# A four-layer graph network: the first layer's weighted terms added as one nine-row product per row block

## What was changed

For each pair a column tile of nine values per node is built (the high part of si of both batches, a one, the low parts, and the high parts and the one again), turned by three transposes, and kept as rows (`fac_t`). The other factor, nine rows of 128 columns per batch, comes from one identity product with the bias and one product per batch (`other_factor`), and is split into high and low parts. One single-pass product of nine rows then replaces the two float32 products of each row block (`rank_one`). The products for `mix`, its DVE operations and the load of `g_i` go. `first_hop` runs a pair's first row with all products of the high parts of the values ahead of those of the low parts. GpSimd sums the weighted inputs to one part (first pair) or two instead of four. Rows 0 to 3 end together, after a row 4 that is run in three parts. Heads and the dst row of the pair before come a row sooner, and the masked maxima start in pair 1, with 28 instead of 30 of 64 done before the squares. The loads and the splitting of the fourth layer's weights move towards the end of the third layer.

```diff
-        SQ_MAXIMA = (1, 2, 5, 7, 0, 0, 0, 2, 3, 7, 0, 3, 1, 3, 0, 0)
-        MAXIMA_BEFORE = 4 * NB - 2
+        SQ_MAXIMA = (1, 2, 5, 7, 1, 1, 0, 2, 3, 7, 0, 3, 1, 3, 0, 0)
+        MAXIMA_BEFORE = 4 * NB - 4
...
+        PARTS = (1, 2, 2, 2)
...
-            def input_sums(p):
-
-                b = bank("mix", p)
-                pe.wait_ge(freed["a"], order[place["x", p, S - 1, 1]])
-                for s in range(S):
-                    for half in range(2):
-                        last = nc.tensor.matmul(ring[:, b, s * D:(s + 1) * D],
-                                                x_sum[:, s, half:half + 1].to_broadcast([P, P]), w0[:, 0:D],
-                                                start=(half == 0), stop=(half == 1))
-                ready(last, "mix", p)
+            def turn_factors(p):
+
+                pe.wait_ge(freed["d"], order[place["v", p, S - 1, 2]])
+                if p > 0:
+                    pe.wait_ge(fac_done, p)
+                for g in range(3):
+                    n = min(3, NB - 3 * g) * 32
+                    last = nc.tensor.transpose(att[0:n, 2, g * P:(g + 1) * P],
+                                               fac_plain[:, 3 * g * 32:3 * g * 32 + n], ident[:])
+                last.then_inc(fac_turned, 1)
...
-                    for n in range(4):
+                    for n in range(PARTS[p]):
...
-            def weighted_sums(p):
-                pe.wait_ge(u_copied, p + 1)
+            def other_factor(p):
+
+                pe.wait_ge(bias_made, 1)
+                if p > 0:
+                    pe.wait_ge(rhs_done, p)
+                to = att[0:PLACES, 1, 0:S * D].rearrange("p (s d) -> p s d", s=S)
+                nc.tensor.matmul(to, ident[:, 0:PLACES], bias0[:].unsqueeze(1).broadcast_to([P, S, D]),
+                                 start=True, stop=False, skip_group_check=True)
+                pe.wait_ge(lhs_made, p + 1)
                 for s in range(S):
-                    last = nc.tensor.matmul(att[:, 1, s * D:(s + 1) * D],
-                                            u_sb[:, s:s + 1].to_broadcast([P, P]), w0[:, 0:D], start=True, stop=True)
+                    last = nc.tensor.matmul(to[:, s, :], lhs[:, s, :, :].rearrange("p g c -> p (g c)"), w0[:, 0:D],
+                                            start=False, stop=True, skip_group_check=True)
                 last.then_inc(sum_ready, 1)
 
-            def relation_hop(p, ib):
+            def first_hop(p):
+
+                if p == 0:
+                    pe.wait_ge(freed["d"], order[place["at", 0, 1]])
+                b = bank("row", p, 0)
+                for jb in range(NB):
+                    if jb % 3 == 0:
+                        pe.wait_ge(v_hi_done, p * 2 * 3 + (S - 1) * 3 + jb // 3 + 1)
+                    for n, a in enumerate((at_hi, at_lo)):
+                        nc.tensor.matmul(ring[:, b, 0:S * D], a[:, jb, 0:P],
+                                         v_hi[:, jb, :, :].rearrange("p s d -> p (s d)"),
+                                         start=(jb == 0 and n == 0), stop=False)
+                for jb in range(NB):
+                    if jb % 3 == 0:
+                        pe.wait_ge(freed["d"], order[place["v", p, S - 1, jb // 3]])
+                    nc.tensor.matmul(ring[:, b, 0:S * D], at_hi[:, jb, 0:P],
+                                     v_lo[:, jb, :, :].rearrange("p s d -> p (s d)"), start=False, stop=False)
+
+            def relation_hop(p, ib, blocks=range(NB)):
+
                 if p == 0:
                     pe.wait_ge(freed["d"], order[place["at", ib, 1]])
-                b = bank("row", p, ib)
-                for jb in range(NB):
-                    if ib == 0 and jb % 3 == 0:
-                        pe.wait_ge(freed["d"], order[place["v", p, S - 1, jb // 3]])
+                b = bank("row", p, ib) if 0 in blocks else place["row", p, ib] % RING
+                for jb in blocks:
                     for n, (a, v) in enumerate(((at_hi, v_hi), (at_hi, v_lo), (at_lo, v_hi))):
                         nc.tensor.matmul(ring[:, b, 0:S * D], a[:, jb, ib * P:(ib + 1) * P],
                                          v[:, jb, :, :].rearrange("p s d -> p (s d)"),
                                          start=(jb == 0 and n == 0), stop=False)
 
-            def relation_mix(p, ib):
+            def rank_one(p, ib):
                 b = place["row", p, ib] % RING
                 if ib == 0:
-                    pe.wait_ge(freed["d"], order[place["mix", p]])
-                for s in range(S):
-                    last = nc.tensor.matmul(ring[:, b, s * D:(s + 1) * D], x_t0(p)[:, s, ib * P:(ib + 1) * P],
-                                            mix[:, s, :], start=False, stop=(s == S - 1))
-                ready(last, "row", p, ib)
+                    pe.wait_ge(fac_done, p + 1)
+                    pe.wait_ge(rhs_done, p + 1)
+                rows = slice(32 * (ib % 3), 32 * (ib % 3) + RANKS)
+                ready(nc.tensor.matmul(ring[:, b, 0:S * D], fac_t[rows, ib // 3, :], rhs_r[rows, :],
+                                       start=False, stop=True), "row", p, ib)
...
+            first_hop(0)
+            turn_factors(0)
+            relation_hop(0, 1)
+            weighted_inputs(0)
+            relation_hop(0, 2)
+            other_factor(0)
+            relation_hop(0, 3)
+            for ib in range(4):
+                rank_one(0, ib)
...
             for p in range(1, PAIRS):
                 values(p)
-                input_sums(p)
                 if p > 1:
                     turn_dst(S * p - S - 1)
-                for ib in range(0, 6, 2):
+                first_hop(p)
+                for ib in range(1, 4):
                     relation_hop(p, ib)
-                    relation_hop(p, ib + 1)
-                    if ib == 2:
-                        weighted_inputs(p)
-                    relation_mix(p, ib)
-                    relation_mix(p, ib + 1)
-                    if ib == 2:
-                        weighted_sums(p)
+                turn_factors(p)
+                relation_hop(p, 4, range(3))
+                weighted_inputs(p)
+                other_factor(p)
+                relation_hop(p, 4, range(3, NB - 1))
+                for ib in range(4):
+                    rank_one(p, ib)
+                relation_hop(p, 4, range(NB - 1, NB))
+                rank_one(p, 4)
                 if p == PAIRS - 1:
                     turn_shift(1)
                 turn(p - 1, 0)
-                relation_hop(p, 6)
-                relation_mix(p, 6)
+                relation_hop(p, 5)
+                rank_one(p, 5)
                 if p == 1:
                     pe.wait_ge(wsd_done, 1)
                 heads(p - 1, 0)
+                relation_hop(p, 6)
+                rank_one(p, 6)
+                turn_dst(S * p - S)
                 if p + 1 < PAIRS:
                     transposes_x(p + 1, 0)
+                else:
+                    turn(p - 1, 1)
                 relation_hop(p, 7)
-                relation_mix(p, 7)
-                turn_dst(S * p - S)
-                turn(p - 1, 1)
+                rank_one(p, 7)
                 if p + 1 < PAIRS:
+                    turn(p - 1, 1)
                     transposes_x(p + 1, 1)
                 heads(p - 1, 1)
                 if p > 1:
...
+                nc.scalar.activation(lhs_rows[:, s, :, :, s], x_sum[:, s, 0:1].unsqueeze(1).broadcast_to([P, 3, 3]),
+                                     ACT.Identity, bias=x_sum[:, s, 1:2]).then_inc(lhs_begun, 1)
...
             def value_high(p, batches=range(S)):
+                if p > 0:
+                    act.wait_ge(fac_turned, p)
+                else:
+                    act.wait_ge(prepared, 1)
                 for s in batches:
                     for g, (b0, n) in enumerate(GROUPS):
                         u = place["v", p, s, g]
                         act.wait_ge(unit_ready, u + 1)
+                        nc.scalar.activation(fac_nr[:, b0:b0 + n, s:s + 7:6],
+                                             v_view(u % RING, n)[:, :, D:D + 1].broadcast_to([P, n, 2]), ACT.Copy)
                         nc.scalar.activation(v_hi[:, b0:b0 + n, s, :], v_view(u % RING, n)[:, :, 0:D], ACT.Copy,
                                              scale=w_r[:, 0:1]).then_inc(v_hi_done, 1)
 
...
+            def copy_factors(p):
+                act.wait_ge(fac_turned, p + 1)
+                nc.scalar.activation(fac_t[:, 0:2, :], att[0:PLACES, 2, 0:2 * P].rearrange("p (g c) -> p g c", g=2), ACT.Copy)
+                nc.scalar.activation(fac_t[0:64, 2, :], att[0:64, 2, 2 * P:3 * P], ACT.Copy).then_inc(fac_done, 1)
+
+            def rhs_high(p):
+                act.wait_ge(sum_ready, p + 1)
+                nc.scalar.activation(rhs_r, att[0:PLACES, 1, 0:S * D], ACT.Copy).then_inc(rhs_hi_done, 1)
...
-                        nc.vector.tensor_copy(s_j[:, b0:b0 + n, s, :], src[:, :, D + 1:D + 2]).then_inc(freed["d"], 1)
```

(216 more changed lines are left out.)

73 lines of the change are left out of this document (49 added, 24 removed).

## What the kernel has to compute

```python
w_j, w_i, w_r = g_w[:d], g_w[d:2 * d], g_w[2 * d]
sj = inputs @ w_j
si = inputs @ w_i
res = si[:, :, None] + sj[:, None, :] + relation[None] * w_r + g_b
agg = jnp.einsum('bij,bjd->bid', res, inputs)
return agg @ weight + bias
```

## The kernel as it stood

| what | before |
|---|---|
| time, median of 3 | 862.85 us (862.5 to 863.75) |
| the profiled execution: its time, and its span in the trace | 862.41 us, 860.3 us |
| TensorE busy | 845.1 us (98%) |
| VectorE, ScalarE, GpSimd busy | 556.9, 287.4, 178.1 us |
| granted TensorE clock, mean | 0.997 |
| chain that ended last | PE 75%, DVE 14%, DMA 5%, ACT 3% |

### Its profile

The page is one execution under the profiler, slowest core; times in us unless marked ns, Lnnn a source line. Parts: engine busy times, 40 slices in busy tenths (PEclk is TensorE's granted clock), DMA queues, the critical chain, the costliest instruction groups (busy, mean ns, idle before and its releaser), DMA issues.

```text
span 860.3 us, 14993 instructions
## 1 busy us (share of the span) xinstructions
PE 845.1 (98%) x6131; PEld 792.9 (92%) x6131; DVE 556.9 (65%) x1374; ACT 287.4 (33%) x588; POOL 178.1 (21%) x238
## 2 busy tenths in 40 slices
PE   8999999999999999999999999999999999999996
PEld 7999999989888899999999999999988888888885
DVE  4577588998899976787678768551433244335555
ACT  5152625264262352425452544342123133210000
POOL 4144425141242530231023102210110000002222
PEclk9999999999999999999999999999999999999998
DMA  7533324055666795200210000000940000490123
GB/s 267 137 136 129 118 98 149 26 216 177 228 238 243 238 310 166 69 8 1 75 50 26 1 1 2 1 2 1 288 105 1 1 1 1 129 248 15 33 66 98
DMA packets 80595, 88.09 MB, mean 102 GB/s; under 512 B 3760, under 2 KB 68336, under 8 KB 79504
## 3 DMA queue, kind: packets, MB, share of 16 engines
q1 hardware_dynamic: 70144, 53.32, 21.0%
q0 software_dynamic: 9664, 33.69, 11.1%
q10 hardware_dynamic: 720, 0.13, 0.1%
HBM read 54.53 MB, written 32.60 MB: 101 GB/s over the span
## 4 chain that ended last, share of the span: by engine, by line
PE 75%; DVE 14%; DMA 5%; ACT 3%; issue 1%; POOL 1%; SPq 0%; POOLq 0%; DVEq 0%; ACTq 0%
PE ring L749 16%; PE att L698 11%; PE ring L773 10%; PE ring L810 9%; PE ring L647 9%; PE ring L712 5%; PE ring L718 3%; DVE r_plain L1338 3%; DVE r_plain L1335 3%; DVE unwanted_plain L1316 2%; PE ring L785 2%; PE ring L796 2%; PE ring L674 2%; PE ring L656 1%; ACT r_plain L1038 1%
## 5 line engine op out<-in xcount | busy, mean ns | idle before, releaser
L749 PE MATMUL ring<-r,at_hi 128*128 128x256 f32 x1024 | 191.8, 288 | 0.0
L749 PEld LDWEIGHTS ring<-r,at_hi 128*128 128x128 f32 x1024 | 159.0, 192 | 0.0
L749 PE MATMUL ring<-r,at_lo 128*128 128x256 f32 x512 | 144.9, 283 | 0.0
L698 PE MATMUL att<-h_ext_plain,r_plain 128*128 128x129 f32 x1024 | 122.4, 276 | 1.7 <-ACT r_plain L1038 1.3
L698 PEld LDWEIGHTS att<-h_ext_plain,r_plain 128*128 128x128 f32 x1024 | 118.3, 192 | 3.5 <-ACT r_plain L1038 3.1
L1038 ACT ACTIVATE r_plain<-r_plain,e_d 128x1024 f32<-128x1024 f32 x64 | 73.4, 1150 | 101.1 <-DVE r_plain L1338 101.1
L749 PEld LDWEIGHTS ring<-r,at_lo 128*128 128x128 f32 x512 | 97.9, 191 | 0.0
L647 PE MATMUL ring<-r,at_hi 128*128 128x256 f32 x512 | 94.4, 286 | 0.5 <-DVE xq L1297 0.3
L1616 POOL TENSOR_TENSOR neg_m<-mv,minus_t 128x8 f32<-128x8 f32 x24 | 13.0, 540 | 359.6 <-DVE mv L1365 170.4
L1316 DVE CUSTOM_DVE_ANT_0 unwanted_plain<-r_plain 128x1024 bf16<-128x1024 bf16 x64 | 84.1, 1315 | 1.4
L773 PE MATMUL ring<-at_hi,r 128*128 128x512 f32 x256 | 82.2, 395 | 0.4
(11 more groups left out here) (152 smaller groups left out, 1446.2 us busy)
## 6 DMA issues: line engine op xcount, KB each, us to landing
r_plain<-shift_row SPq DMA_DIRECT2D x8, 1024.0 KB, 5.3
plain_kept<-r POOLq DMA_DIRECT2D x16, 512.0 KB, 5.0
square_kept<-r POOLq DMA_DIRECT2D x32, 256.0 KB, 4.0
r_plain<-in_adj_dram SPq DMA_DIRECT2D x8, 512.0 KB, 8.9
transposed_kept<-at_hi POOLq DMA_DIRECT2D x8, 512.0 KB, 4.3
transposed_kept<-at_lo POOLq DMA_DIRECT2D x8, 512.0 KB, 4.9
r_plain<-dst_row SPq DMA_DIRECT2D x8, 512.0 KB, 4.1
r_plain<-in_adj_dram POOLq DMA_DIRECT2D x8, 512.0 KB, 5.0
```

What stands on the lines that cost most here:

```text
L698: last = nc.tensor.matmul(att[:, k0, k * (D + 1):(k + 1) * (D + 1)], pt(g)[:, (b0 + k) * P:(b0 + k + 1) * P], h_ext[:, b % S, jb, :], star ...
L749: nc.tensor.matmul(ring[:, b, 0:S * D], a[:, jb, ib * P:(ib + 1) * P], z(hop, lo)[:, jb, :], start=(jb == 0 and n == 0), stop=False)
```

## A guess before measuring

TensorE was taken to bound the four pairs: 862.85 us, less 13.5 shed there and 1.5 at the start, plus 2 for round trips and value stage and 1 in the squares, gives 850.9, so 851 us; range 845.5 to 857.

## On the chip

New time over old: 0.9943, so faster.

| what | before | after |
|---|---|---|
| time, median | 863.3 us (862.5 to 864.04) | 857.95 us (857.7 to 859.67) |
| ratio | | 0.9943, 95% interval 0.9928 to 0.9958 |
| profiled execution: time, span | 862.41, 860.3 us | 858.02, 856.2 us |
| TensorE busy, idle (span less busy) | 845.1, 15.2 us | 837.0, 19.2 us |

The change makes the kernel 0.57% faster, 5.4 us; 12 were forecast. TensorE's busy time fell by 8.1 us where 13.5 were forecast, and its idle time rose by 4.0 us.

The account below looks back on a forecast made before the run.

Parts of the forecast that it names:

- 13.5 were forecast: In the four pairs: TensorE sheds 3.3 us net a pair, 13.5 us over four, shortening the kernel almost in full.
- the 1.5 that the forecast came to: Outside TensorE's shed work: 1.5 us less at the start, 2 us more for round trips and value stage, 1 in squares.
- The eight nine-row products priced like any other product of a row: In each pair: a product costs 0.12 us whatever it multiplies, so the eight added ones take 1.0 us.
- The other prices: Per pair on TensorE: 5.8 us removed; added, 0.65 us for three transposes, 0.45 us twice for the other factor.
- 3.3 had been forecast: Per pair: removing 5.8 us and adding 1.0 and 2.5 us, TensorE sheds 3.3 us net.
- 2 us for round trips and the value stage: In the pairs: new round trips, mostly hidden by row 4, and more small ScalarE and DVE operations add 2 us.
- The round trip of the other factor: In the pairs: from TensorE through DVE, TensorE and ScalarE to DVE, mostly hidden by row 4; within the 2 us.
- 1.5 us at the start for the load of g_i that goes: At the start: without that load, landing at 14.3 us, the adjacency's first parts are split sooner, saving 1.5 us.
- 1 us for two more maxima in the squares: In the squares: DVE, already busy 78.5 of 84.5 us, gets two more maxima, adding 1 us.

## Afterwards

### Why the gain was under half of the forecast

The forecast was 851 us; the kernel took 857.95 us, 0.57% under the kernel before. The direction and the place were right: TensorE bounds the pairs, and what left its program shortened them. The main causes of the shortfall are two: the nine-row products cost 2.1 us a pair in place of 1.0, and DVE began on the values of pair 2 some 2.4 us late. In the profiled executions TensorE's busy time fell by 8.1 us and not by 13.5; 3.6 of the missing 5.4 us are the dear borders of the nine-row products, for with the same product over 96 partitions the busy time was 833.4 us instead of 837.0. And its idle time rose by 4.0 us and not by the 1.5 that the forecast came to: by 1.0 in pair 1, 2.7 in pair 2 and 1.5 from the squares on, against 1.1 less in pair 3 and 0.1 less at the start.

- **The eight nine-row products priced like any other product of a row, 0.12 us each and 1.0 us a pair: the step that failed.** A lone nine-row product starts 0.21 us after the 128-row product ahead of it, and the next starts 0.31 us after it, so it costs 0.40 us. In pairs 1 to 3 four of the eight stand alone; the four of rows 0 to 3, next to each other, cost 0.51 us together. That makes 2.1 us a pair in place of 1.0. With the product run over 96 partitions both gaps were 0.12 us, and pairs 1 and 3 were 1.2 and 1.05 us shorter (40.1 to 38.9 and 37.9 to 36.8 us). The other prices hold up as a sum: in that kernel TensorE's busy time in these two pairs was 3.0 and 3.9 us under the kernel before, where 3.3 had been forecast. The price of 0.12 us had been read from products of one form that follow each other. The Trainium skill, "TensorEngine Tiling (Array Packing)", section Key Properties, says that a change of tiling mode drains TensorE; the trace agrees, with 0.21 and 0.31 us at the borders of the nine-row form and 0.12 us at those of the 96-row form. That these borders are such a drain is inferred.
- **2 us for round trips and the value stage: too little, and in the wrong place.** The round trip of the other factor is short, as forecast: TensorE waits 0.2 us for it (and 0.7 us in pair 1 for GpSimd's weighting). What was not seen is that the first three maxima stand ahead of the values of pair 2 in DVE's order. DVE waited 2.85 us for the spread dst row, until TensorE had begun on those values, and the maxima then took until 95.6 us: from the first value product to the first row TensorE took 6.0 us, where pairs 1 and 3 take 3.5 and 3.6. Pair 2 became 1.8 us longer instead of 3.3 us shorter. Putting the values first gave nothing by itself (859.8 us): the maxima then ran beside GpSimd's weighting of the inputs, at 2.2 to 3.3 us each instead of 1.2, and TensorE waited 2.5 us for the row factors, with its granted clock at 0.50 for some 7 us behind the wait. With the weighting of pairs 1 to 3 left out as well the kernel took 853.5 us and pair 2 40.0 us; with the weighting alone left out it took 856.0 us and pair 2 42.0 us. The Trainium skill, "SBUF — State Buffer", section Who interferes with whom, says that a DVE instruction with two inputs from SBUF contends with a GpSimd instruction that reads SBUF. These maxima have two such inputs, and the trace agrees: 2.8 us beside GpSimd's product, 1.2 us without it. The sign stood in the trace of the kernel before: three of its maxima, beside the same weighting, took 2.9 to 3.4 us.
- **Meeting 851 us with three edits is in part luck.** Leaving out the weighting takes 0.23% of the time before, the values first 0.27% more, the 96 rows 0.34% more (ratios 0.9943, 0.9920, 0.9893, 0.9859, each within about 0.0015). Most of these intervals overlap with the next, so a single step is sized only roughly, while the whole is clear. The kernel with all three took 850.6 us, but not in the way forecast: pair 2 was 1.5 us shorter than before and pair 3 5.0 us, where 3.3 us were put down for each, and from the squares on it was 1.9 us longer. As these kernels leave out or change part of the computation, they show where the time went and are no better version.
- **1.5 us at the start for the load of g_i that goes: the first row came sooner, but the time was not kept.** The first row starts 1.4 us sooner, at 17.6 instead of 19.0 us. Up to pair 1, though, TensorE is idle for 3.6 us, against 3.7 before, since it now waits 0.7 us for a split part of the adjacency later on. The 3.3 us gained in this stretch are almost all busy time (51.0 to 47.9 us). Whether the load of g_i was what held the first row up was not tried by itself.
- **1 us for two more maxima in the squares: near in size, the reason not shown.** From the squares on the kernel is 1.4 us longer. With the two maxima moved back ahead of the squares, in a kernel that also had the values first and the 96 rows, that stretch was no shorter (685.0 against 684.2 us). In the profile after, DVE waits 4.1 and 1.9 us at the start of the third layer for stores of the squares to end, 4.4 us in the kernel before, and TensorE then waits 1.2 us for a softmax tile. Why the stores end later was not tried.

### What to carry to other kernels

Price a small matmul by its borders with its neighbours and not by its columns: a product of few rows between full ones can cost three times its place in a run of equal ones (0.40 against 0.12 us here), while four of them next to each other cost 0.13 us each. Ending more rows together was not tried. When a queue's work is moved forward, look at what stands behind it in the same engine's order and at what it waits for there; a wait for a transfer ahead of work that empties TensorE's banks is a wait of TensorE. Work moved out of a gap may meet more of another engine's work than before; an instruction that takes 3.4 us in one place of the trace and 1.2 us in the others shows beforehand where two engines hold each other up.

### What was not expected of the hardware

- Lone nine-row products between 128-row products: 0.21 us before and 0.31 us after each, against 0.12 us in either place for a 96-row product of the same columns. Three nine-row products next to each other, on partitions 0, 32 and 64, start 3 to 4 ns apart.
- DVE's two-input maximum beside GpSimd's product took up to 3.3 us instead of 1.2 us, and GpSimd's two products 5.8 us instead of 3.8 us (GpSimd's spans are rough): in this stretch both sides lost. In pair 2 of the kernel before GpSimd's products kept 3.8 us beside a maximum of 2.9 us.
- With the values first, a stretch of 2 us in which TensorE was busy for 0.11 us was followed by some 7 us in which the granted clock fell to 0.50 (1.2 GHz), at full busy share; with the 96 rows alone it was 0.50 in the 2 us that followed 2 us with TensorE busy for 0.55 us. In the profiled run of the change as it is, with a longest wait of 1.6 us in the pairs, the clock stayed at 1.00.
